# Two maxima over all partitions on TensorE and VectorE instead of GpSimd, and the second FFN bias added in PSUM

### Which function is being tuned?

```python
def _quant_per_tensor(x):
    scale = jnp.maximum(jnp.max(jnp.abs(x)), MIN_RANGE) / QP      # MIN_RANGE 1e-6, QP 127
    return (_ste_round(x / scale), scale)
def _qlinear(x2d, w, b):
    xq, sx = _quant_per_tensor(x2d)
    wq, sw = _quant_per_tensor(w)
    out = jnp.matmul(xq, wq.T) + b[None, :]
    return out * (sw * sx)
...
h = h + _L0_attn_ref(_layernorm(h), ...)
h = h + _L0_ffn_ref(_layernorm(h), w1, b1, w2, b2)   # _qlinear, gelu, _qlinear: x (1024, 256), w1 (1024, 256), w2 (256, 1024)
h = h + _L1_attn_ref(_layernorm(h), ...)             # Mamba, two layers
h = h + _L1_ffn_ref(_layernorm(h), ...)
```

### What was edited?

The two reductions over partitions (n=2 and n=3) become three steps. TensorE turns the column of 128 maxima into one row in PSUM bank 3; VectorE takes the maximum of that row into one word of `m.top`; TensorE multiplies a row of 128 ones (an element of the identity, broadcast) with it, which puts the value into all partitions of bank 2, from where the quantiser reads it. The second bias is multiplied by the identity into bank 0 ahead of the second product, which adds to it, so that one VectorE operation scales both. GpSimd's two reductions and its two operations on `b2` are gone, and its clearing of `m.padded` waits for `x_scale` instead of for the bias. The two maxima of the weights stay on GpSimd.

```diff
+MAX_ROW_BANK, MAX_ALL_BANK = 3, 2
 # shared_tensor
+        def largest(n, ready, turned, top, everywhere):
+            pe.wait_ge(ready, 1)
+            pe.transpose(ps[0:1, MAX_ROW_BANK, 0:P], m.most[:, n:n + 1], m.ident).then_inc(turned, 1)
+            pe.wait_ge(top, 1)
+            pe.matmul(ps[:, MAX_ALL_BANK, 0:1], m.ident[0:1, 0:1].broadcast_to((1, P)), m.top[0:1, n - 2:n - 1],
+                      start=True, stop=True).then_inc(everywhere, 1)
...
         for g in range(GROUPS):
             turn(g, FFN_NORM)
+        largest(2, s["x_most"], s["x_turned"], s["x_top"], s["x_all"])
         for g in range(GROUPS):
             expand(g)
+        pe.wait_ge(s["a"][A], M)
+        pe.matmul(ps[:, 0, 0:D], m.ident, m.b2, start=True, stop=False)
+        largest(3, s["a_most"], s["a_turned"], s["a_top"], s["a_all"])
         pe.wait_ge(s["w2_q"], 1)
         pe.wait_ge(s["a_q"], 1)
         for k in range(M):
-            ins = pe.matmul(ps[:, 0, 0:D], m.hq[A][:, k, :], m.w2q[:, k, :], start=(k == 0), stop=(k == M - 1))
+            ins = pe.matmul(ps[:, 0, 0:D], m.hq[A][:, k, :], m.w2q[:, k, :], start=False, stop=(k == M - 1))
 # shared_vector
+        def largest_of_row(n, turned, top):
+            v.wait_ge(turned, 1)
+            v.tensor_reduce(m.top[0:1, n - 2:n - 1], ps[0:1, MAX_ROW_BANK, 0:P], AX, ALU.max).then_inc(top, 1)
-        def quantiser(n):
-            own.step(v.tensor_scalar(m.scale[:, n:n + 1], m.alls[:, n:n + 1], 1e-6, 1.0 / 127.0, ALU.max, ALU.mult))
+        def quantiser(n, largest):
+            own.step(v.tensor_scalar(m.scale[:, n:n + 1], largest, 1e-6, 1.0 / 127.0, ALU.max, ALU.mult))
...
         v.tensor_reduce(m.most[:, 2:3], m.x_parts, AX, ALU.max).then_inc(s["x_most"], 1)
+        largest_of_row(2, s["x_turned"], s["x_top"])
         v.wait_ge(s["x_all"], 1)
-        quantiser(2)
+        quantiser(2, ps[:, MAX_ALL_BANK, 0:1])
...
         v.tensor_reduce(m.most[:, 3:4], m.a_parts, AX, ALU.max).then_inc(s["a_most"], 1)
+        largest_of_row(3, s["a_turned"], s["a_top"])
         v.wait_ge(s["a_all"], 1)
-        quantiser(3)
+        quantiser(3, ps[:, MAX_ALL_BANK, 0:1])
...
         v.wait_ge(s["a_scale"], 1)
-        v.wait_ge(s["b2_added"], 1)
         v.wait_ge(s["ffn_sum"], 1)
 # shared_pool
-        over_partitions(2, s["x_most"], 1, s["x_all"], 1)
-        over_partitions(3, s["a_most"], 1, s["a_all"], 1)
-        res = m.res[:, 0, :]
-        pool.wait_ge(s["a_scale"], 1)
-        own.step(pool.tensor_scalar(m.b2, m.b2, m.prod[:, 1:2], 1.0, ALU.mult, ALU.mult))
-        own.settle()
-        pool.tensor_tensor(res, res, m.b2, ALU.add).then_inc(s["b2_added"], 1)
-        pool.wait_ge(s["b2_added"], 1)
+        pool.wait_ge(s["x_scale"], 1)
         own.step(pool.memset(m.padded, 0.0))
         own.settle()
```

More of the change, by code:

```diff
@@ L65 @@
 PART_PAIRS = ((0, 0), (0, 1), (1, 0))
-KEPT, FIRST, WEIGHTS, ENCODER, GROUP_WORDS = 3609, 17408, 8704, 5408, 8704
+KEPT, FIRST, WEIGHTS, ENCODER, GROUP_WORDS = 3611, 17408, 8704, 5408, 8704
 CONST_PARTS = [P, 2, TILES, 1, P, T, T]
@@ L136 @@
     m1_sum m1 veff_sum veff keff_sum keff w_most w_all w1_q w2_q
-    x_most x_all x_scale a_most a_all a_scale a_q b2_added ffn_sum own_stats own_log_var own_rstd own_z
+    x_most x_turned x_top x_all x_scale a_most a_turned a_top a_all a_scale a_q ffn_sum own_stats own_log_var own_rstd own_z
     a_exp a_neg v_own p_own"""
@@ L186, in place @@
     m.x_parts, m.a_parts, m.prod = a.take(GROUPS), a.take(6), a.take(2)
+    m.top = a.take(2)
     m.scores = a.take(8)
@@ L902, in quantise_weight @@
             v.wait_ge(s["w_all"], n + 1)
-            quantiser(n)
+            quantiser(n, m.alls[:, n:n + 1])
             quantise(flat((m.ffn_w1, m.ffn_w2)[n]), n, flat((m.w1q, m.w2q)[n]), (s["w1_q"], s["w2_q"])[n])
```

### What does the profiler show before the change?

The page is one execution under the profiler, slowest core; times in us unless marked ns, Lnnn a source line. Parts: engine busy times, 40 slices in busy tenths (PEclk is TensorE's granted clock), DMA queues, the critical chain, the costliest instruction groups (busy, mean ns, idle before and its releaser), DMA issues. The chain is left out here.

```text
span 434.7 us, 9946 instructions; the slowest of 8 cores (426.3 to 434.7 us)
## 1 busy us (share of the span) xinstructions
PE 332.4 (76%) x4403; PEld 259.4 (60%) x4404; DVE 266.5 (61%) x437; ACT 163.8 (38%) x342; POOL 76.5 (18%) x66
## 2 busy tenths in 40 slices
PE   3999979796679995479999555291299977997556
PEld 2888859676565774466556444130299656986445
DVE  1433662577636855846615999655249992499932
ACT  3433671252223431222243131183256732677222
POOL 0000010500412530011200001100208800097000
PEclk9999999987589997589988655565575887759979
DMA  7999200742000003020000000000000000000000
GB/s 176 338 303 313 86 1 1 204 147 81 2 5 0 0 3 100 5 100 0 2 0 3 5 3 2 0 0 0 2 0 2 0 0 2 0 2 2 0 0 12
DMA packets 9114, 20.62 MB, mean 47 GB/s; under 512 B 2220, under 2 KB 3886, under 8 KB 8176
## 3 DMA queue, kind: packets, MB, share of 16 engines
q1 hardware_dynamic: 9072, 20.00, 14.9%
HBM read 19.87 MB, written 0.13 MB: 46 GB/s over the span
## 5 line engine op out<-in xcount | busy, mean ns | idle before, releaser
L421 PE MATMUL banks<-rounded_group 128*128 128x512 f32 x192 | 46.3, 404 | 7.1 <-DVE rounded_group L765 7.1
L421 PEld LDWEIGHTS banks<-rounded_group 128*128 128x128 f32 x192 | 37.5, 196 | 15.1 <-DVE rounded_group L765 7.1
L1310 PE MATMUL banks<-group,kept 128*128 128x256 f32 x128 | 36.8, 439 | 10.6 <-DVE group L1468 10.6
L1600 ACT ACTIVATE banks<-encoder,kept 128x120 f32<-128x120 f32 x128 | 38.0, 350 | 15.6 <-DVE group L1461 12.8
L1405 POOL TENSOR_TENSOR group<-encoder,group 128x1024 f32<-128x1024 f32 x16 | 37.2, 2357 | 29.6 <-DVE encoder L1444 29.6
L1208 POOL TENSOR_SCALAR kept<-kept 128x4 f32<-128x4 f32 x12 | 2.7, 225 | 210.8 <-DVE kept L745 210.8
L1310 PEld LDWEIGHTS banks<-group,kept 128*128 128x128 f32 x128 | 26.4, 217 | 19.4 <-DVE group L1468 15.4
L1461 DVE TENSOR_TENSOR_SCAN group<-banks,group 128x1024 f32<-128x1024 f32 x16 | 36.5, 2281 | 0.0
L765 DVE TENSOR_TENSOR rounded_group<-first,rounded_group 128x512 fp32r<-128x512 f32 x24 | 15.4, 688 | 29.0 <-ACT rounded_group L1028 24.4
L754 DVE TENSOR_SCALAR group<-kept 128x256 f32<-128x256 f32 x48 | 20.6, 492 | 15.5 <-POOL kept L1211 15.5
L471 PE MATMUL banks<-kept,group 128*128 128x128 f32 x96 | 20.7, 339 | 5.0 <-DVE group L754 5.0
(11 more groups left out here) (190 smaller groups left out, 644.1 us busy)
## 6 DMA issues: line engine op xcount, KB each, us to landing
first<-tok_x SPq DMA_DIRECT2D x16, 256.0 KB, 7.8
first<-tok_w SPq DMA_DIRECT2D x8, 256.0 KB, 6.3
weights<-ffn_w SPq DMA_DIRECT2D x2, 1024.0 KB, 10.0
first<-mam_in SPq DMA_DIRECT2D x2, 1024.0 KB
weights<-mod_w SPq DMA_DIRECT2D x2, 1024.0 KB
encoder<-enc_wqkv SPq DMA_DIRECT2D x2, 768.0 KB
weights<-mla SPq DMA_DIRECT2D x1, 1024.0 KB, 14.5
first<-mam_out SPq DMA_DIRECT2D x2, 512.0 KB
```

Source lines behind the costliest of these rows:

```text
L421: ins = pe.matmul(ps[:, 4 * g + t, :], m.w1_split[:, k % W1_SLOTS, w, t * P:(t + 1) * P], m.x_split[g][:, k % X_SLOTS, x, :], start=(k == ...
L1310: ins = pe.matmul(bank, m.ident, m.work[:, n, j].rearrange("p m t -> p (m t)"), start=False, stop=(part == PARTS - 1 and j == CH - 1))
L1600: ins = act.activation(steps_of(decay[:, j, i, :])[:, :, 1:T], steps_of(m.delta[:, k, :])[:, :, 1:T], ACT.Exp, scale=m.decay_rate[:, l, k, ...
```

### How fast was the old version?

| | |
|---|---|
| median of three runs | 439.9 us (439.89 to 441.03) |
| span of the profiled execution, slowest core (core 0) | 434.7 us (all cores 426.3 to 434.7) |
| PE busy | 332.4 us, 76% |
| DVE busy | 266.5 us, 61% |
| ACT busy | 163.8 us, 38% |
| POOL busy | 76.5 us, 18% |
| mean granted TensorE clock, core 0 | 0.807 |
| granted clock, 276.5 to 280 us and 297 to 305 us | 0.50 |

### Faster or slower?

New time over old: 0.9867, so faster.

The changed kernel takes 434.66 us (median of four runs, 433.96 to 435.47), the kernel before 440.46 us beside it (four runs). The ratio is 0.9867 with a 95% interval of 0.984 to 0.9894: 4.7 to 7.0 us less, 5.8 us by the medians. Executions in which the cores of one die show a lower granted clock and the time comes out over 1% longer are left out of the experiments' times.

What follows compares the result with a forecast made beforehand. No engine was taken as full: a chain of short VectorE steps, broken twice by waits for GpSimd, sets the pace. Terms -2.2 + 0.5 - 4.3 = -6.0 us give 433.9 us, 8 times in 10 between 431.8 and 436.6.

Steps and rivals of the forecast that it cites:

- The changeover out: Second bias: with the bias in PSUM, VectorE's addition starts some 0.1 us after TensorE's product, no longer awaiting GpSimd; gain 4.3 us.
- The changeover in: First maximum: VectorE's 3.3 us wait for GpSimd's late reduction is replaced by 1.1 us on TensorE and VectorE; gain 2.2 us.
- The new route: At both maxima: a turn, a row maximum, a product and three hand-overs at 0.1 us each, estimated at 1.1 us.
- The second maximum: Before the second quantiser: GpSimd, already set up, cost only 0.56 us of idleness; TensorE and VectorE need 1.1, losing 0.5 us.
- the product with ones: Last step replacing GpSimd's reduction at each maximum: a one-column TensorE product, put at 0.2 us.
- The turn: First step replacing GpSimd's reduction at each maximum: TensorE turns a column of 128 maxima, put at 0.4 us.
- the row maximum: Middle step replacing GpSimd's reduction at each maximum: on VectorE, put at 0.2 us, from 0.15 for a one-column maximum.
- The early clearing is off the path: GpSimd's clearing of the padded rows, moved earlier, was claimed to lie off the path; no time was booked for it.
- The removed changeovers have no later user: After the stage: no later GpSimd operation would bring the removed changeovers back; no time was booked for this.
- feared slower clock in the Mamba block: Way to a slower kernel: the Mamba stage, started earlier, gets a lower clock and gives back 6 us; slower had chance 0.02.
- feared 2.5 us for a small product on an idle TensorE: Way to a slower kernel: the small products on an idle TensorE cost 2.5 us each; slower had chance 0.02.

### Why was the prediction right, term by term?

The forecast was 433.9 us, 6.0 below the 439.9 of before; measured are 434.66 us, 5.8 below the 440.46 us of the kernel before beside it. The main cause is GpSimd's changeover into and out of its reduction over partitions. In the kernel before, GpSimd's configuration record (MODIFY_POOL_CONFIG) stands at 274.2 us and the first reduction starts at 279.69, 5.5 us later, of which 2.9 us fall after VectorE's column was ready (276.81). After the second reduction one stands at 298.1, and the scaling of the bias starts at 305.15, 7.0 us later, though the scale was ready at 298.68. The reductions themselves take 0.38 and 0.35 us. The changed kernel needs neither changeover in this stage.

- **The changeover out, 4.3 us forecast for the addition with the bias: right, and the main part.** From the second quantiser to the addition it was 8.19 us (median of the eight cores) and is 4.06: 4.13 less. One reduction added to GpSimd, with a result that nobody reads, brought 3.4 us of the stage and 4.5 us of the time back (435.18 against 430.73 us; the stage is the surer figure, as the second time is the median of three executions).
- **To whom that gain belongs was put too simply.** The forecast booked it under the move of the bias into PSUM. Either half of the change brings it alone: with the maxima moved and the bias left on GpSimd the piece takes 4.26 us, with the bias moved and the maxima left on GpSimd 4.06. On top of the moved maxima, the move of the bias is worth 0.20 us of this piece, and no time of the whole resolves it. The sum was not touched by this, since both were done.
- **The changeover in, 2.2 us forecast at the first maximum: 2.11 measured** (3.68 to 1.57). Two misses nearly cancel, which is luck. The new route takes 1.42 us, not 1.1, and the old wait was 0.2 us longer in the median of the cores than on core 0, from which it was read.
- **The second maximum, a loss of 0.5 us forecast: 0.86 measured** (0.72 to 1.58), again the route at 1.42 instead of 1.1. The mis-sized term is the product with ones: 0.58 us and not 0.2. Its moving side has one column, but in float32 it is recorded as two products, each with a weight load of 128 columns (0.50 us for the two loads). The turn (0.37 against 0.4) was right; the row maximum took 0.28 against 0.2.
- **"The early clearing is off the path": wrong, 0.38 us.** GpSimd now clears the padded rows beside VectorE's rounding of the first group. The clearing takes 1.10 us instead of 0.63 and VectorE's write 1.08 instead of 0.69, and the hidden layer waits for that write (3.84 us after the quantiser instead of 3.46). With the clearing held until the rounding was over it was 3.45.
- **"The removed changeovers have no later user": right for this kernel.** GpSimd's next addition, in the Mamba block, starts at 312.28 us, at once after VectorE's end at 312.20. It would not have held with the second maximum left on GpSimd, as the last section shows.
- **Not forecast: the hidden layer took 0.44 us less** (13.66 to 13.22). On core 0 the granted TensorE clock in most of it was 0.65 before and 0.88 after, and ScalarE's sixteen operations went from 11.88 us to 11.31. All cores go the same way: from TensorE's first product of the layer to 2 us before the second maximum the clock was 0.67 to 0.83 before and 0.85 to 0.91 after. With the bias moved and both maxima left on GpSimd it was 0.80 to 0.84, and the piece took 13.49 us. The kernels with the first maximum on TensorE and VectorE lie between 13.22 and 13.41. What raised the clock was not tried.

Together -2.11 + 0.86 - 4.13 + 0.38 - 0.44 = -5.44 us; the stage shrank by 5.46, and 0.84 us less stand behind the barrier, a piece that differs by up to 2.0 us among the kernels of this study (120.97 to 122.98), though all share its code. So the closeness of the total, 5.8 against 6.0, is in part luck: the stage that the forecast summed lost 5.5, and the rest came from behind the barrier, where the forecast had put nothing. The feared slower clock in the Mamba block did not come (on core 0, from 330 to 430 us, 0.79 before and 0.85 after), nor did the feared 2.5 us for a small product on an idle TensorE (0.37 and 0.58 us).

The Trainium skill, "GPSIMD Engine Reference", section "Instruction dispatch", says that the first call to a freshly loaded kernel of GpSimd pays for loading its code, about 6 us once the wait for its event is taken off, "with no visible profile instruction". The trace has a gap of that size, but differs on when it is paid. In the kernel before it is 5.5 us from the configuration (274.2 us) to the reduction (279.69) with the wait for the column in it, and 2.9 us without. With only the second maximum on GpSimd the configuration stood at 287.0 us, the column was ready at 301.79 and the reduction started at 302.00: after 15 us of slack the call paid nothing. The time runs from the configuration, not from the call.

The Trainium skill, "SBUF — State Buffer", section "Who interferes with whom", says that VectorE in a two-port mode and GpSimd lock each other out of a shared port for a whole instruction. The two lengthened operations, and their return to 0.69 and 0.63 us once apart, fit it; which mode VectorE was in no run here shows.

### What carries over to other kernels?

Price a GpSimd operation that needs a changeover by what stands on both sides of it, not by its busy time: here two reductions of 0.38 and 0.35 us kept VectorE idle for 3.3 us at the first and for 6.45 us behind the second. Look in GpSimd's rows for "issue" of 5 us or more next to a reduction. Then either take the reduction away, or leave 6 us between GpSimd's last ordinary operation and the reduction's input, and up to 8 us between the reduction and the moment when the next ordinary operation is needed, with no barrier in between. Where the slack ahead is there already, as at the second maximum, GpSimd's answer (0.72 us) beats turn, row maximum and product (1.58 us). When two moves in one change remove the same wait, try each alone before crediting either.

### What did the runs show of the hardware that was not expected?

The changeover goes with the kind of operation, not with every change of instruction. Clearing memory needs none: in the kernel with only the bias moved it ran 0.96 us after a reduction, released by VectorE, and the next reduction answered in 0.72 us as if nothing had stood between. GpSimd's scaling and its additions pay, and so do its products behind the reductions of the weights (6.83 us of "issue" in the kernel before). This is the view of the reduction's line in the kernel before and in the kernel with only the bias moved. MODIFY_POOL_CONFIG is the configuration, in GpSimd's instruction queue (POOLq); it comes twice ahead of each changeover, and the times are those of the first and last start. The clearing starts at 284.51 us, after the last of them, so the second reduction needed none.

```profile
L1222 POOLq MODIFY_POOL_CONFIG  x4: 11/11/11, 85.3 to 274.2; - x4
```
```profile
L1238 POOLq MODIFY_POOL_CONFIG  x4: 11/11/11, 87.3 to 277.5; - x4
```

The way back runs from a configuration too. It stands on the line of the next ordinary operation, and GpSimd comes to it in the order of its program, without waiting for that operation's input. These are the kernel before, the maxima-only kernel with an unused reduction added (core 7), and the kernel with the first maximum and the bias moved, whose next ordinary operation after the reduction lies behind the barrier; the last line is that kernel's way in:

```profile
L1265 POOLq MODIFY_POOL_CONFIG  x2: 83/83/83, 298.1 to 298.1; - x2
```
```profile
L1285 POOLq MODIFY_POOL_CONFIG  x2: 83/83/83, 299.3 to 299.4; - x2
```
```profile
L1635 POOLq MODIFY_POOL_CONFIG  x2: 11/11/11, 310.1 to 310.1; - x2
```
```profile
L1240 POOLq MODIFY_POOL_CONFIG  x4: 6/8/11, 83.9 to 287.0; - x4
```

The operations start at 305.15, 306.37 and 316.89 us, 7.0, 7.0 and 6.8 us after their configurations. Over all eight cores of these three kernels and of the one with only the bias moved it is 6.8 to 7.8 us; into the reduction it is 5.5 to 6.0 us on the eight cores of the kernel before. In the third kernel the changeover thus moved into the Mamba block, to the first addition there (core 0, released by VectorE at 311.57):

```profile
302.00 0.38 POOL L1240 PARTITION_ALL_REDUCE kept<-kept  x1 [15.29 <-DVE kept L1010]
311.22 0.35 DVE L1485 TENSOR_SCALAR encoder<-encoder 128x256 f32<-128x256 f32 x1 [0.94 <-ACT encoder L1031]
...
316.89 0.71 POOL L1635 TENSOR_TENSOR encoder<-encoder,first 128x256 f32<-128x256 f32 x1 [14.50 <-issue]
```

It started 5.3 us after it could have and 14.5 us after the reduction, because the configuration came only once the barrier had ended (ScalarE's first operation behind it starts at 310.04). In the changed kernel the same operation followed its release at once (312.28 us, after VectorE's end at 312.20). Nothing in the profile waited for it there. A removed wait of this kind can therefore turn up in a later stage, and the profile calls it "issue" there too.
